# Idle products in TensorE's gaps, and separate PSUM banks for the second batch's contexts

## The diff under test

A helper issues n products of the identity with a tile of ones into a bank that is free at that point; nothing reads them. It is called at seven places of PE's program; the two inside the loop over the tokenizer's layers run twice, so there are nine fillers in all. In the attention the context of batch b and half m goes to bank 2b + m in place of m, and the products wait for `a_qT_ready` in both batches.

```diff
@@ -314,6 +314,11 @@
             for b in range(B):
                 sp.dma_start(H[H_ROWS[2]:TILE, b * NT + 2, :], a["txt"][b]).then_inc(txt_in, 16)
 
+        def idle_products(to, n):
+
+            for k in range(n):
+                nc.tensor.matmul(bank[:, to, 0:128], ident[:, :], ones[:, :], start=True, stop=True)
+
         def tokenizer_tensor(pe):
 
             n = PK // PATCH_LOADS
@@ -323,6 +328,7 @@
                 last = nc.tensor.matmul(bank[:, 0, :], conv_w[:, k, :], patches[:, k, :], start=(k == 0), stop=(k == PK - 1))
             last.then_inc(conv_done, 1)
             pe.wait_ge(masks_ready, 1)
+            idle_products(7, 7)
             pe.wait_ge(convT_ready, 1)
             for b in range(B):
                 for j in range(T_J):
@@ -337,6 +343,7 @@
                 last.then_inc(turned, 1)
 
             for l in range(T_LAYERS):
+                idle_products(0, 4 if l else 8)
                 for b in range(B):
                     tok_turn(2 * l, b, 4)
                 pe.wait_ge(t_w_in[0], 16)
@@ -398,6 +405,7 @@
                                                     tfold[:, b, c, :], start=(c == 0), stop=(c == IC - 1))
                     last.then_inc(tproj_done, 1)
 
+                idle_products(0, 4)
                 for b in range(B):
                     tok_turn(2 * l + 1, b, 5)
                     if b == 0:
@@ -721,6 +730,7 @@
                                  scale=0.0).then_inc(presets, 1)
 
         def attn_tensor(pe):
+            idle_products(4, 17)
             turn(pe, xn, full, 2, normed, normed_base(NORM_A))
             pe.wait_ge(a_in, 80)
             pe.wait_ge(xT_ready, turn_base(TURN_A, 1))
@@ -740,17 +750,14 @@
             for b in range(B):
                 for m in range(2):
                     n = CH[m]
-                    if b == 0:
-                        pe.wait_ge(a_qT_ready, m + 1)
-                    else:
-                        pe.wait_ge(tctx_ready, T_LAYERS * B + m + 1)
+                    pe.wait_ge(a_qT_ready, b + 1)
                     pe.wait_ge(a_kabs_ready, (b + 1) * NT)
                     for j in range(NT):
                         i = b * NT + j
-                        nc.tensor.matmul(bank[0:n, m, 0:n], a_kv[:, i, m * 128:m * 128 + n],
+                        nc.tensor.matmul(bank[0:n, 2 * b + m, 0:n], a_kv[:, i, m * 128:m * 128 + n],
                                          a_kv[:, i, D + m * 128:D + m * 128 + n], start=(j == 0), stop=(j == NT - 1))
                     for j in range(NT):
-                        last = nc.tensor.matmul(bank[0:n, m, 256:257], a_kabs[:, b * NT + j, m * 128:m * 128 + n],
+                        last = nc.tensor.matmul(bank[0:n, 2 * b + m, 256:257], a_kabs[:, b * NT + j, m * 128:m * 128 + n],
                                                 ones[0:TILE, 0:1], start=(j == 0), stop=(j == NT - 1))
                     last.then_inc(tctx_done, 1)
             for b in range(B):
@@ -809,13 +816,13 @@
                 for m in range(2):
                     n = CH[m]
                     dve.wait_ge(tctx_done, T_LAYERS * B + b * 2 + m + 1)
-                    step(nc.vector.tensor_scalar(a_ksum[0:n, b, m:m + 1], bank[0:n, m, 256:257], 1e-12, None, ALU.max))
+                    step(nc.vector.tensor_scalar(a_ksum[0:n, b, m:m + 1], bank[0:n, 2 * b + m, 256:257], 1e-12, None, ALU.max))
                     step(nc.vector.tensor_scalar(a_qsum[0:n, m, b:b + 1], a_qsum[0:n, m, b:b + 1], 1e-12, None, ALU.max))
                     step(nc.vector.reciprocal(a_ksum[0:n, b, m:m + 1], a_ksum[0:n, b, m:m + 1]))
                     step(nc.vector.reciprocal(a_qsum[0:n, m, b:b + 1], a_qsum[0:n, m, b:b + 1]))
                     step(nc.vector.tensor_tensor(a_rec[0:n, b, m:m + 1], a_ksum[0:n, b, m:m + 1],
                                                  a_qsum[0:n, m, b:b + 1], ALU.mult))
-                    nc.vector.scalar_tensor_tensor(a_ctx[0:n, b, m, 0:n], bank[0:n, m, 0:n], a_rec[0:n, b, m:m + 1],
+                    nc.vector.scalar_tensor_tensor(a_ctx[0:n, b, m, 0:n], bank[0:n, 2 * b + m, 0:n], a_rec[0:n, b, m:m + 1],
                                                    head16[0:n, 0:n], ALU.mult, ALU.mult).then_inc(tctx_ready, 1)
             for i in range(TILES):
                 dve.wait_ge(tproj_done, T_LAYERS * B + i + 1)
@@ -963,6 +970,7 @@
                                                     stop=(c == F1C - 1 and x == 1))
                     last.then_inc(down_done, 1)
 
+            idle_products(4, 16)
             turn_twice(pe, NORM_M)
             pe.wait_ge(router_in, 32)
             pe.wait_ge(xT_ready, turn_base(TURN_A, 2))
@@ -1583,6 +1591,7 @@
                     turn_last(pe, b, (SIDE, SIDE + 1))
 
             s = Tensor()
+            idle_products(0, 35)
             pe.wait_ge(presets, PRESETS)
             begin(s)
             with pe.Fori(0, LAYERS - 1) as n:
```

## What the kernel has to compute

```python
h = _L0_tok_ref(x, ...)                     # conv, 2 layers: softmax(q), softmax(k), ctx = k v, ff; then LN and head
h = jnp.concatenate([h, txt], axis=1)
h = h + _L0_attn_ref(_layernorm(h, axis=-1), ...)   # L1-normalised q, k; kv = k^T v per head; out = q kv; projection
h = h + _L0_ffn_ref(_layernorm(h, axis=-1), ...)    # rms norm, router softmax, top 2 of 8, silu(gate) * up, down
h = h + _L1_attn_ref(_layernorm(h, axis=-1), ...)   # 8 layers: softmax attention, 12 heads, and an MLP
h = h + _L1_ffn_ref(_layernorm(h, axis=-1), ...)    # 8 experts, capacity 2
```

## Baseline

| what | value |
|---|---|
| time, median of 3 runs | 1152.35 us (1146.64 to 1153.22) |
| profiled execution, its own time | 1150.64 us |
| its span | 1148.9 us |
| its mean granted PE clock | 0.944 |
| PE busy | 1032.7 us (90%) |
| PEld (weight loads) busy | 801.6 us (70%) |
| DVE busy | 723.0 us (63%) |
| ACT busy | 545.3 us (47%) |
| chain that ended last, by engine | PE 75%, DVE 12%, ACT 6%, issue 4% |

### One profiled run, no edit

How to read it: one execution, slowest core, us unless ns; L and a number is a source line. 1 busy time by engine, 2 the same in 40 slices (tenths; PEclk the granted TensorE clock), 3 DMA queues, 4 the chain that set the end, 5 groups by cost and what they waited for, 6 DMA issues and landing times.

```text
span 1148.9 us, 19459 instructions
## 1 busy us (share of the span) xinstructions
PE 1032.7 (90%) x7017; PEld 801.6 (70%) x7017; DVE 723.0 (63%) x1749; ACT 545.3 (47%) x960; POOL 82.2 (7%) x136
## 2 busy tenths in 40 slices
PE   5988779999589999999999989999999998899998
PEld 2757448999357667667667757757666665799997
DVE  0755448676666657666666666666666665387875
ACT  0443363443154463554455455355356355576552
POOL 1011001000001001001000010010100100100000
PEclk9889757999679999999999999999999998899999
DMA  9200002331210121130130131031031030323100
GB/s 351 78 1 1 1 1 76 90 91 45 61 48 12 47 68 34 46 95 7 46 101 3 44 101 28 19 101 47 0 100 47 0 91 2 110 78 97 52 18 16
DMA packets 36941, 64.74 MB, mean 56 GB/s; under 512 B 7224, under 2 KB 22880, under 8 KB 36128
## 3 DMA queue, kind: packets, MB, share of 16 engines
q1 hardware_dynamic: 36896, 64.13, 19.7%
HBM read 41.78 MB, written 0.44 MB: 37 GB/s over the span
## 4 chain that ended last, share of the span: by engine, by line
PE 75%; DVE 12%; ACT 6%; issue 4%; DMA 1%; POOL 1%; ACTq 0%; SPq 0%; DVEq 0%
PE bank L695 11%; PE bank L893 10%; PE bank L1577 8%; PE bank L1528 8%; PE bank L1542 6%; PE bank L1501 5%; PE bank L961 3%; PE bank L2085 3%; ACT probs L1628 3%; PE bank L1478 2%; PE bank L1465 2%; DVE minus_max L1744 2%; PE bank L1549 2%; PE bank L2086 1%; PE bank L323 1%
## 5 line engine op out<-in xcount | busy, mean ns | idle before, releaser
L1744 DVE TENSOR_REDUCE minus_max<-bank 96x2 fp32r<-96x576 f32 x288 | 211.9, 749 | 71.9 <-PE bank L1501 69.7
L1628 ACT ACTIVATE probs<-bank 96x576 f32<-96x576 f32 x288 | 170.4, 642 | 60.1 <-PE bank L1528 55.9
L1501 PE MATMUL bank<-qk_stack 127*96 127x288 f32 x576 | 163.9, 371 | 9.5 <-DVE minus_max L1744 7.0
L1528 PE MATMUL bank<-qk_stack 128*96 128x288 f32 x576 | 121.9, 324 | 24.8 <-ACT probs L1628 23.5
L1528 PEld LDWEIGHTS bank<-qk_stack 128*96 128x96 f32 x576 | 75.1, 164 | 85.8 <-ACT probs L1628 77.2
L1501 PEld LDWEIGHTS bank<-qk_stack 127*96 127x96 f32 x576 | 86.5, 170 | 47.9 <-DVE minus_max L1744 27.5
L695 PE MATMUL bank<-xT,w 128*128 128x288 f32 x384 | 112.5, 418 | 6.8 <-ACT xT L1601 6.8
L1577 PE MATMUL bank<-w,hidT 128*96 128x192 f32 x576 | 110.1, 328 | 0.7 <-ACT hidT L1635 0.7
L1542 PE MATMUL bank<-probs,v_ext 128*32 128x288 f32 x1152 | 101.5, 425 | 1.9
L1577 PEld LDWEIGHTS bank<-w,hidT 128*96 128x96 f32 x576 | 89.2, 163 | 3.9 <-issue 2.8
L1635 ACT ACTIVATE hidT<-bank,m_cols 128x288 f32<-128x288 f32 x96 | 48.1, 501 | 82.6 <-PE bank L695 82.6
(11 more groups left out here) (325 smaller groups left out, 1910.0 us busy)
## 6 DMA issues: line engine op xcount, KB each, us to landing
qk_stack<-qk_parts SPq DMA_DIRECT2D x96, 216.0 KB, 3.6
w<-in_w SPq DMA_DIRECT2D x12, 576.0 KB, 5.3
w<-in_w_a SPq DMA_DIRECT2D x12, 384.0 KB, 4.5
patches<-in_patches SPq DMA_DIRECT2D x4, 1024.0 KB, 10.1
gate_up_w<-in_gate_up_a SPq DMA_DIRECT2D x8, 384.0 KB, 3.5
gate_up_w<-in_gate_up_b SPq DMA_DIRECT2D x16, 192.0 KB, 4.0
w<-in_w_b SPq DMA_DIRECT2D x16, 192.0 KB, 4.6
down_w<-in_down SPq DMA_DIRECT2D x8, 288.0 KB, 2.9
```

Source lines behind the costliest of these rows:

```text
L1501: last = nc.tensor.matmul(bank[0:TILE, 2 * (u % 2) + r, 0:TOK], qk_stack[0:SHIFT_ROW, b, 2 * g + r, 0, j * TILE:(j + 1) * TILE], qk_stack[ ...
L1528: last = nc.tensor.matmul(bank[0:TILE, 2 * (u % 2) + r, 0:TOK], qk_stack[:, b, 2 * g + r, 1, t * TILE:(t + 1) * TILE], qk_stack[:, b, 2 * ...
L1628: nc.scalar.activation(probs[0:TILE, u % 4, :, :], bank[0:TILE, 2 * (u % 2):2 * (u % 2) + 2, 0:TOK], ACT.Exp, scale=float(DH) ** -0.5).the ...
L1744: nc.vector.tensor_reduce(minus_max[:, j, 2 * g:2 * g + 2], bank[0:TILE, 2 * (u % 2):2 * (u % 2) + 2, 0:TOK], AX.X, ALU.max, negate=True). ...
```

## A guess before measuring

At the changed places TensorE's short bursts between waits for VectorE and ScalarE were taken to set the end, slowed by the lower clock. Gains summing to 16.5 us gave 1136 us, within 1125 to 1147 us 8 times in 10.

## Measured

Change in run time: -1.6%.

The kernel took 1134.07 us (median of four executions, 1126.76 to 1137.55), against 1152.13 us before (four executions, 1146.64 to 1153.22). The ratio is 0.984, with a 95% interval of 0.982 to 0.987. The profiled execution of the changed kernel took 1134.68 us, with a span of 1132.9 us and a mean granted clock of 0.969; before it was 1150.64 us, 1148.9 us and 0.944. The four executions lie up to 10.8 us apart, and the granted clock goes with the time: 0.977 in the one of 1126.76 us, 0.964 in the one of 1137.55 us. PE's busy time rose from 1032.7 to 1038.0 us while the span fell by 16.0 us, so the busy share says nothing about the gain.

The account below looks back on a forecast made before the run.

Parts of the forecast that it names:

- tokenizer's five slow bursts: Tokenizer: if the clock stays up, each slow burst gives back about 1.6 us; 5 of these 8 us counted.
- query products: Attention's query products, at a granted 0.62 before: would give about 2.5 us, counted as 2.
- contexts and attention products, banks of their own: Attention: own banks remove the 1.49 us wait and the second batch's contexts run ahead at full clock; about 3.5 us.
- projection: Attention's projection, at a granted 0.50 before: would halve, some 5 us; 2.5 counted, as attention products ahead wait for VectorE.
- mixture's turning: Turning in the mixture, at a granted 0.50 before: counted 1.5 us, because VectorE was busy 3.56 of its 6.10 us.
- layers' entry: Entry to the layers, where most time is VectorE's row maxima and a DMA: counted 2 us.
- the layers after it: Layers behind their entry: claimed untouched, so nothing counted.
- the way to a slower kernel: Clock falls anyway, half-speed fillers; the 70 before the layers outlast their gap by about 7 us; about 1160 us.

## Review

### Why the prediction held, and which terms were off

1136 us was forecast, with a range of 1125 to 1147 us; 1134.07 us was measured. The main cause is the one that the prediction named. In the gaps of the tokenizer, the attention and the mixture TensorE's granted clock fell to the lower of its two levels, and the products behind the gaps ran at half speed; with idle products in the gaps they run at the upper level. Three measurements show that this makes the gain. The idle products alone, with the contexts in their old banks, took 1133.58 us, as little as the whole change. The banks alone took 1147.21 us, 0.3% under before. And the change with idle products of one column in place of 128, in the same number and at the same places, took 1156.13 us: those fill the gaps as long (0.95 against 1.06 us for eight records), but the granted clock fell to 0.51 and 0.63 behind them, and the bursts were as slow as before. A filled queue brings nothing; the clock brings the gain. The layers, whose code is the same, vary by some us from run to run, so the parts are best read at the layers' first own idle products: there the idle products alone are 12.64 us ahead of the kernel before the change, the banks alone 1.75 us, both together 16.64 us.

The terms of the sum, by the starts of the same work in the two traces:

| term | counted, us | measured, us |
|---|---|---|
| tokenizer's five slow bursts | 5 | 8.75 (to the attention's query products) |
| query products | 2 | 2.47 |
| contexts and attention products, banks of their own | 3.5 | 3.71 |
| projection | 2.5 | 0 |
| mixture's turning | 1.5 | 1.45 (2.51 won, 1.06 lost) |
| layers' entry | 2 | 0.26 |
| the layers after it | 0 | -0.64 |
| sum | 16.5 | 16.0 |

That the sum came within 0.5 us is luck in part: the tokenizer gave 3.75 us more than counted, and the projection, the layers' entry and the layers together 4.9 us less. The executions of the changed kernel alone spread from 1126.76 to 1139.28 us.

- **Tokenizer, too low.** The prediction priced a burst at 1.6 us but counted only 5 of the 8 us, because waits remain behind the idle products. The waits did remain (0.66 and 0.73 us at the feed-forward's entry), but the clock held through them: every window of the tokenizer behind its first idle products shows 1.00. All five bursts paid, 8.68 us in all by the start of the attention's turning (124.69 against 116.01 us); counting less was the error, and the price of a burst was right (3.60 us became 1.97 us).
- **Projection, a step that failed.** It was counted with half of its possible 5 us, because the attention products ahead of it still wait for VectorE. It got nothing: 10.67 us at a granted 0.50, before and after. The clock fell at about 137 us, in the attention products, although PE had waited only 0.31 us there: the doubt was the right one, and it cost the whole term. That the projection is slow through the clock alone was right: with 16 more idle products directly ahead of it, it took 5.85 us at 1.00. Those cost 3.68 us themselves, so that about 1 us of the 5 was left by its end. In that execution the clock was already at 1.00 in the attention products, so whether idle products there would lift it is not shown.
- **Mixture's turning, right in sum, and not as told.** It gained more than counted, since it runs at 1.00, but the idle products ahead of it, issued while the clock was still low from the projection, took 5.99 us in a gap of some 4.7 us and gave 1.06 us of it back. This is what the prediction had named as the way to a slower kernel (idle products at half speed outlast their gap), in one place. At the layers' entry, where it put 7 us on that, the clock was at 1.00 and 70 records took 8.00 us.
- **Layers' entry, too high.** 2 us were counted, 0.26 us came. The gap was filled and the clock was at 1.00 at its end, but fell between 284 and 285 us, in the next waits for VectorE (1.52 and 1.62 us); most of the entry then ran at 0.5 to 0.6 again. Against the kernel before the change the entry gained 0.26 us; with the idle products ahead of the mixture and the layers taken out, the stretch from the first gate product to the layers took 1.03 us more.
- **Banks: the 3.5 us are there, and beside the idle products do not reach the end.** The projection starts 3.71 us sooner relative to the contexts than before (2.83 us with the banks alone), and 4.3 us sooner than with the idle products alone. But the changed kernel took 1134.07 and 1137.00 us in two sets of four executions, and the idle products alone 1133.58 us. "The layers after it are untouched" is what failed: their code is, but they took 801.35 and 800.37 us in the two profiles of the changed kernel and 796.35 us with the idle products alone. Part of the difference is short drops of the clock inside the layers, about 1.7 us each (0.59 in a window of 4 us). That these drops moved because the layers start 4 us sooner is only argued, and the rest of the difference is open.

The Trainium skill, page "TensorE: Matmul & The Clock Gate", section "What's actually happening", says that the default state of the clock is the throttled one, "and activity releases the throttle". The trace agrees in the gaps (1.00 behind idle products of 128 columns). It also shows a limit to reading this from a profile: the projection was busy for 10.60 of 10.60 us and stayed at 0.50.

### What to carry to other kernels

Before a slow burst of products is put down to its shape, look for the same shape elsewhere in the trace and at the granted clock of both windows: 3.60 against 1.97 us for the same eight records was the whole case here, and idle products in the gap ahead were a cheap cure where the gap was known and long enough. Check the granted clock behind them, since the same number with one column in place of 128 left it at 0.51 and 0.63. Count their length at the clock that they will themselves start at: 32 records took 3.84 us at 1.00 and 5.99 us where they began at 0.50. And judge a small part of a change by marks near it rather than by the end: behind the marks, the same layers differed by up to 10 us between two kernels (796.35 and 806.22 us).

### What the runs showed of the hardware that had not been expected

- Busy time in the profile does not tell whether the clock holds. Idle products of one column were as long and kept it no better than none; the projection, with no gap at all, stayed at 0.50 for 10.6 us, while idle products of 128 columns that followed it at 149.90 us were at 1.00 from about 154.5 us on.
- Deep inside the layers, where PE is busy more than nine tenths of the time, the clock drops shortly at a few places (0.59 in the window from 420 to 424 us, about 1.7 us of time). The Trainium skill, page "TensorE: Matmul & The Clock Gate", section "A second HAM failure mode: psum-queue depth-cycling", describes a kernel whose PE idles briefly and often between groups of products, so that the clock swings between its levels; such waits do stand around this drop (0.47 and 0.29 us). They do not decide it alone: with the idle products alone the same two waits, 0.47 and 0.29 us at the same place in the layers, passed without a drop. Which place is hit differs from kernel to kernel, and in part between two executions of one kernel; the place near 420 us was hit in both profiles of the changed kernel. What decides it is open.
